# Layer 0's output gate as half-height tiles on half of two PSUM banks, with one buffer

## The chip, the cores and the metric

One NeuronCore of a Trainium2 chip runs the kernel. The metric is the device time of one execution in microseconds (us), the median of the runs shown. Engines: PE is TensorE (PEld its weight loads), DVE is VectorE, ACT is ScalarE, POOL is GpSimd, SP is SyncE, which issues all transfers.

## What is computed

The input x has shape (1, 256, 256, 64). Two residual layers follow each other, each a gated triangle product. Layer 0, which the change touches, is in the reference (mask and layer 1's own form left out):

```python
def _L0_conv_ref(z, mask, ...):            # z = group norm of x
    zn = _ln(z, ln_in_w, ln_in_b)
    a = m * sigmoid(zn @ w_ag + b_ag) * (zn @ w_ap + b_ap)
    b = m * sigmoid(zn @ w_bg + b_bg) * (zn @ w_bp + b_bp)
    p = jnp.einsum('bikc,bjkc->bijc', a, b)
    x = _ln(p, ln_out_w, ln_out_b) @ w_z + b_z
    g = sigmoid(zn @ w_g + b_g)
    return x * g

x = x + _L0_conv_ref(_gn(x), ...)
x = x + _L1_conv_ref(_gn(x), ...)
```

The change is about one line of it: g, the gate of the output.

## The kernel before, in words

**Layout.** The image's 256 x 256 positions of 64 channels are held as 64 groups (NG) of four rows (GR). A row is a 128 x 128 matrix: partition k holds channel k mod 64 of the even columns (k < 64) or of the odd columns (k >= 64), and the free axis counts 128 column pairs. A group is thus 128 x 512, one PSUM bank of fp32. The normalised input zn is kept in SBUF as two fp16 parts, high and low (`half(g, 0)`, `half(g, 1)`), and the weights likewise (`w_hi`, `w_lo`); a product of the two takes three matmuls, high x high, high x low and low x high.

**Weights.** The gate's weight matrix w_g is 64 x 64. So that one full-height matmul serves both column parities, it stands as a 128 x 128 block matrix with w_g in the upper left and lower right corner and zeros elsewhere (columns E_G to E_Z of `w_hi` and `w_lo`). The output of a row is then 128 column pairs x (64 even channels, 64 odd channels).

**Stages.** Load and transpose x; normalise it; four chunks of layer 0, each a projection (all rows, a quarter of the channels) and the einsum (`chunk`); layer 0's finish; the same for layer 1 with its own finish. In `project` the projection's units of eight rows alternate in layer 0 between two forms: a plain one with 24 full-height matmuls, and one with split rows, where the two 64-partition halves are separate matmuls of 64 x 128 weights and 64 x 64 moving data, written to two banks (48 for a unit).

**Layer 0's finish** (steps from 482 us to 656 us of the profile) is where the change lies. It runs 64 steps, written out by hand in each engine's own program, tied by semaphores; the order within an engine is the order of its code. For step g:
- VectorE (`finish_steps`, L1439) and GpSimd (L1068) each scale one half of p's tile of group g by the row norm (`pn_done`, `pn_done_p`). SyncE has loaded p in blocks of eight groups and x in slots of four, ahead.
- TensorE transposes that tile (L783, `tb_done`), then, for g from 4 on (AHEAD), waits for a sigmoid and makes the gate of group g: `project_gate`, twelve matmuls of 128 x 128 x 128 in fp16 (all matmuls of the helper `mm` show as L505). The gates of groups 0 to 3 were made ahead, during the last projection, in banks 0 to 3. The other gates go to bank 0 or 1 in turn, g % 2: two buffers.
- TensorE then makes the output product z of group g - 1: a bf16 matmul of 512 columns that sets the bias, and four fp32 products (eight matmul records). Then it transposes the new x of group g - 3 (L815, `x1tr_done`) into bank 2 or 3.
- ScalarE copies the transposed tile to SBUF (L1003, `pt_ready`), applies the sigmoid to the gate (L1008, `sg_done`) into one of four SBUF tiles, and scales the new x of group g - 4 to fp16 (L1016).
- VectorE multiplies z by the gate, called y here (L1448, `y_done`), makes the low part of the new x (L1462) and its statistics (L1454). GpSimd adds y to x (L1077, `xadd_done`). At steps 3, 6 and 9 VectorE also finishes a quarter of the row norms (`rstd_rows`, L1384 to L1387).

The wait ahead of the gate keeps its bank: with two buffers the gate of group g asks for the sigmoid of group g - 2:

```python
if AHEAD <= g < NG:
    pe.wait_ge(sg_done, g - 1)
    project_gate(g)
```

Of the kernel before, what the change touches and what calls it, by code (L numbers as in the profile page):

```python
# [34 lines left out]
CH = 64  # L35
P = 128
ROW = 2 * CH
GR = 4
# [13 lines left out]
AHEAD = 4  # L52
# [23 lines left out]
E_G = NQ * 2 * QW  # L76
# [20 lines left out]
def build(nc, x, mask, w0, w1, bias0, bias1, vecs, consts, norm_consts, spread, ones3, out):  # L97
# [5 lines left out]
    ACT = mybir.ActivationFunctionType  # L103
# [10 lines left out]
    with ctx:  # L114
        def sb(name, cols, dt=f32):
            return ctx.enter_context(nc.sbuf_tensor(name, [P, cols], dt))

        def sem(name):
            return ctx.enter_context(nc.semaphore(name))
# [18 lines left out]
        T = sb("T", 36)  # L138
        table_tmp = sb("table_tmp", 12)
        PS = ctx.enter_context(nc.psum_tensor("PS", [P, 8, BANK], f32))  # L140


        w_hi, w_lo = (EFF[:, 0:E_Z].bitcast(f16)[:, i * E_Z:(i + 1) * E_Z] for i in range(2))

        def half(g, i):

            return halves[:, ds(g * (2 * BANK) + i * BANK, BANK)]
# [72 lines left out]
        sg = [WK[:, 4 * BANK:5 * BANK], WK[:, 5 * BANK:6 * BANK], MS[:, 0:BANK], MS[:, BANK:2 * BANK]]  # L220
# [73 lines left out]
        g_done = sem("g_done")  # L294
        sg_done = sem("sg_done")
# [20 lines left out]
        def new_x_bank(g):  # L316

            return g % 2 + (0 if isinstance(g, int) and g >= NG - 2 else 2)
# [44 lines left out]
        def reached(eng, semaphore, value):  # L363

            if not isinstance(value, int) or value > 0:
                eng.wait_ge(semaphore, value)
# [136 lines left out]
        def _(pe):  # L503
            def mm(dst, lhsT, rhs, start=True, stop=True):
                return nc.tensor.matmul(dst, lhsT, rhs, start=start, stop=stop)  # L505
# [19 lines left out]
            for q in range(2):  # L525
                for h in range(2):
                    src = maskn.rearrange("p (h c q) -> p h q c", h=2, q=2)[:, h, q]
                    last = nc.tensor.transpose(PS[:, 7, (2 * q + h) * P:(2 * q + h + 1) * P], src, ident)
# [88 lines left out]
            for layer in range(2):  # L617
# [3 lines left out]
                def rows_times(bank, g, r, column):  # L621

                    dst = bank[:, r * ROW:(r + 1) * ROW]
                    hi, lo = (half(g, i)[:, r * P:(r + 1) * P] for i in range(2))
                    mm(dst, hi, w_hi[:, ds(column, ROW)], True, False)
                    mm(dst, hi, w_lo[:, ds(column, ROW)], False, False)
                    return mm(dst, lo, w_hi[:, ds(column, ROW)], False, True)
# [39 lines left out]
                        last.then_inc(proj_done[layer], 1)  # L667

                def project_gate(g):
                    if layer == 0:  # L670
                        for r in range(GR):
                            last = rows_times(PS[:, g if g < AHEAD else g % 2, :], g, r, E_G)
                        last.then_inc(g_done, 1)
                    else:
                        bank, hi, lo = PS[:, g % 4, :], w_hi[:, E_G:E_Z], w_lo[:, E_G:E_Z]
                        mm(bank, hi, half(g, 0), True, False)
                        mm(bank, lo, half(g, 0), False, False)
                        mm(bank, hi, half(g, 1), False, True).then_inc(gate1_done, 1)

                def chunk(q):  # L680
                    for n in range(AP, NP):
                        project(q, n)
                    if q < NQ - 1:
                        for n in range(AP):
                            project(q + 1, n)
                    else:
                        for g in range(AHEAD):

                            pe.wait_ge(prod_done[layer], q * NP + (NP - 3 + g // 2))
                            project_gate(g)  # L690
# [54 lines left out]
                if layer == 1:  # L745
# [5 lines left out]
                    for step in range(NG + 2):  # L751
                        g = step
# [6 lines left out]
                        g = step + 2  # L759
# [3 lines left out]
                        g = step - 2  # L763
                        if 0 <= g < NG:
                            pe.wait_ge(o_done, g + 1)
                            reached(pe, ob_ready, g - 1)
                            for r in range(GR):
                                last = nc.tensor.transpose(PS[:, 6 + g % 2, r * P:(r + 1) * P],  # L768
                                                           x1sum[:, g % 4, r:BANK:GR], ident)
# [6 lines left out]
                for step in range(NG + 3):  # L776
                    g = step
                    if g < NG:
                        pe.wait_ge(pn_done, g + 1)
                        pe.wait_ge(pn_done_p, g + 1)  # L780
                        reached(pe, pt_ready, g - 1)
                        for r in range(GR):
                            last = nc.tensor.transpose(PS[:, 4 + g % 2, r * P:(r + 1) * P], pn[:, g % 2, r, :], ident)  # L783
                        last.then_inc(tb_done, 1)
                    if AHEAD <= g < NG:

                        pe.wait_ge(sg_done, g - 1)
                        project_gate(g)
                    g = step - 1
                    if 0 <= g < NG:  # L790

                        pe.wait_ge(pt_ready, g + 1)
                        reached(pe, y_done, g - 1)
                        bank = PS[:, 6 + g % 2, :]
                        mm(bank, ONES3[:, :], BROW[:, :].unsqueeze(1).to_broadcast([P, GR, ROW]), True, False)
                        for r in range(GR):
                            last = mm(bank[:, r * P:(r + 1) * P], pt[:, g % 2, r * P:(r + 1) * P], w_out,
                                      False, r == GR - 1)
                        last.then_inc(z_done, 1)
                    g = step - 3  # L800
                    if 0 <= g < NG:

                        pe.wait_ge(xadd_done, g + 1)
                        if g < 2:

                            pe.wait_ge(sg_done, g + 3)
                        if g < NG - 2:

                            reached(pe, x1split_done, g - 1)
                        else:  # L810

                            pe.wait_ge(sg_done, NG)
                        for r in range(GR):
                            row = g * GR + r
                            last = nc.tensor.transpose(PS[:, new_x_bank(g), r * P:(r + 1) * P],  # L815
                                                       xb[:, row // HR % HS, row % HR, :], ident)
                        last.then_inc(x1tr_done, 1)
# [13 lines left out]
        def _(act):  # L831
# [63 lines left out]
            for layer in range(2):  # L895
# [99 lines left out]
                def finish_steps(g0, n_steps, lo):  # L995

                    for k in range(n_steps):
                        g = g0 + k
                        if lo[0] <= k < lo[1]:
                            act.wait_ge(tb_done, g + 1)  # L1000

                            reached(act, z_done, g - 1)
                            nc.scalar.activation(pt[:, k % 2], PS[:, 4 + k % 2, :], ACT.Copy).then_inc(pt_ready, 1)  # L1003
                            ahead = isinstance(g, int) and g < AHEAD
                            act.wait_ge(g_done, g + 1)

                            reached(act, xadd_done, g - 3)
                            nc.scalar.activation(sg[k % 4], PS[:, k if ahead else k % 2, :], ACT.Sigmoid,  # L1008
                                                 scale=T[:, 22:23]).then_inc(sg_done, 1)
                        if lo[2] <= k < lo[3]:  # L1010
                            h = g - 4

                            act.wait_ge(x1tr_done, h + 1)
                            act.wait_ge(bn_done, h + (1 + NG))
                            bank = new_x_bank(h) if isinstance(h, int) else 2 + k % 2
                            nc.scalar.activation(half(h, 0), PS[:, bank, :], ACT.Identity, scale=T[:, 25:26]  # L1016
                                                 ).then_inc(x1t_ready, 1)

                finish_steps(0, 16, (0, 16, 4, 16))
                with act.Fori(1, NG // 16) as i:  # L1020
                    finish_steps(i * 16, 16, (0, 16, 0, 16))
                finish_steps(NG, 4, (0, 0, 0, 4))
                root(NT + 3, T[:, 5:6], T[:, 4:5])
                root(NT + 4, T[:, 17:18], T[:, 16:17], ahead=False)
# [578 lines left out]
```

## Time and profile before

| what | us |
|---|---|
| median of 3 runs | 1078.99 |
| lowest and highest | 1077.98, 1082.49 |
| the profiled execution, its own time | 1081.22 |
| its span, first to last instruction | 1079.4 |

The profile shows one execution. Times in its rows count from the start of the span. An engine's busy time leaves out what it waits; matmuls are pipelined and their ends are modelled, so what a matmul costs is read from one start to the next start, not from its duration. The chain of waits is followed back from the last instruction, at each point to what released it, and says which work set the end.

### The profile page before, as it was taken

The page shows a single profiled execution, that of the slowest core. Times are in us where ns is not written, and L with a number is a line of the kernel's source. Part 1 is how long each engine was busy: PE and PEld are TensorE (multiplying, and loading weights), DVE is VectorE, ACT ScalarE, POOL GpSimd, SP SyncE. Part 2 cuts the span into 40 slices and gives each one's busy share as a digit, 9 for nine tenths or more (in the row PEclk, how much of TensorE's full clock was granted, in tenths as well). Part 3 has the DMA queues.
Part 4 walks back from the last instruction along what each step waited for, and adds up shares of the span by engine and source line. Part 5 has one row for each costly group of instructions (what it writes and reads, how often), then busy time and mean ns, then how long its engine had stood idle before and what let it go on. Part 6 is the DMA issues. An engine that isn't in the chain of part 4 may idle for free.

```text
span 1079.4 us, 38130 instructions
## 1 busy us (share of the span) xinstructions
PE 982.6 (91%) x15292; PEld 782.4 (72%) x15292; DVE 796.1 (74%) x1272; ACT 679.9 (63%) x1104; POOL 550.2 (51%) x480
## 2 busy tenths in 40 slices
PE   5689997699999999969999995999999999699997
PEld 5533443598888988968999994778878787555554
DVE  6836778776868768679888887756646565589997
ACT  5748775465656666565777763666848576546664
POOL 0002556781651907416777771663909467145553
PEclk9979999799999999989999997999999999899999
DMA  9900000002103021289999920003040220699994
GB/s 347 351 10 1 2 2 2 2 4 98 62 32 129 4 118 42 71 231 251 195 193 211 201 59 1 4 32 129 4 155 6 84 77 20 179 213 274 293 272 155
DMA packets 173205, 121.86 MB, mean 113 GB/s; under 512 B 69764, under 2 KB 152068, under 8 KB 173064
## 3 DMA queue, kind: packets, MB, share of 16 engines
q1 hardware_dynamic: 173064, 119.73, 41.2%
q8 instruction: 119, 1.95, 0.8%
q14 instruction: 22, 0.18, 0.1%
HBM read 69.38 MB, written 50.33 MB: 111 GB/s over the span
## 4 chain that ended last, share of the span: by engine, by line
PE 69%; DVE 12%; issue 9%; DMA 4%; POOL 2%; ACT 2%; SPq 1%; DVEq 1%; POOLq 0%; ACTq 0%
PE PS L505 61%; DVE WK L1411 4%; DMA AB<-x 3%; PE PS L783 3%; PE PS L815 2%; PE PS L592 2%; POOL XT_ALL L1033 1%; POOL AB L360 1%; DMA AB<-k_scratch 1%; PE PS L519 1%; DVE XT_ALL L1462 1%; DVE WK L1415 1%; ACT WK L913 1%; SPq L374 0%; DVE WK L1335 0%
## 5 line engine op out<-in xcount | busy, mean ns | idle before, releaser
L505 PE MATMUL PS<-EFF,XT_ALL 64*128 64x64 f16 (+1 forms) x10368 | 344.9, 201 | 9.0 <-POOL XT_ALL L1033 3.4
L505 PEld LDWEIGHTS PS<-EFF,XT_ALL 64*128 64x128 f16 (+1 forms) x10368 | 317.9, 97 | 41.9 <-issue 15.8
L505 PE MATMUL PS<-AB 64*128 64x128 bf16 (+2 forms) x2058 | 235.0, 281 | 20.6 <-DVE XT_ALL L1300 7.7
L505 PEld LDWEIGHTS PS<-AB 64*128 64x128 bf16 (+2 forms) x2058 | 197.0, 121 | 58.6 <-DVE XT_ALL L1300 14.5
L913 ACT ACTIVATE WK<-PS,T 128x512 f32<-128x512 f32 x256 | 174.4, 685 | 95.8 <-PE PS L505 84.3
L1097 POOL TENSOR_TENSOR AB<-WK,AB 128x512 f32 x128 | 145.2, 1165 | 110.5 <-ACT AB L923 109.7
L360 POOL TENSOR_TENSOR AB<-WK,MS 128x512 f32 x96 | 130.5, 1390 | 106.3 <-DVE WK L1335 106.2
L1033 POOL TENSOR_TENSOR XT_ALL<-AB,XT_ALL 128x512 f16<-128x512 f32 x60 | 70.9, 1187 | 137.7 <-DVE XT_ALL L1300 134.3
L1107 POOL TENSOR_TENSOR WK<-XT_ALL 128x512 f32 (+1 forms) x64 | 73.8, 1156 | 83.7 <-PE PS L768 58.2
L1343 DVE TENSOR_TENSOR WK<-PS,WK 128x512 f32<-128x512 f32 x128 | 85.7, 686 | 32.5 <-ACT WK L913 32.5
L1335 DVE TENSOR_TENSOR WK<-PS,WK 128x512 f32<-128x512 f32 x128 | 86.7, 689 | 30.9 <-ACT WK L913 25.2
L1359 DVE BATCH_NORM_STATS2 REC<-WK 128x512 f32 x64 | 44.4, 695 | 56.8 <-ACT WK L942 56.8
L964 ACT ACTIVATE WK<-PS,T 128x512 f32<-128x512 f32 x64 | 49.4, 777 | 50.7 <-PE PS L505 50.7
L1415 DVE SCALAR_TENSOR_TENSOR WK<-WK,T 128x512 f32<-128x512 f32 x64 | 76.1, 1189 | 6.7
L942 ACT ACTIVATE WK<-PS,T 128x512 f32<-128x512 f32 x64 | 44.1, 689 | 51.6 <-PE PS L505 51.6
L505 PE MATMUL PS<-XT_ALL,AB 128*128 128x512 f32 x128 | 75.3, 675 | 0.0
L873 ACT ACTIVATE XT_ALL<-PS,T,CF 128x512 f32<-128x512 f32 x64 | 49.8, 778 | 34.9 <-PE PS L505 34.3
L949 ACT ACTIVATE WK<-PS 128x512 f32<-128x512 f32 x64 | 41.1, 643 | 47.2 <-PE PS L505 45.6
L505 PEld LDWEIGHTS PS<-EFF,WK 128*128 128x128 f32 x512 | 68.5, 194 | 1.8
L505 PE MATMUL PS<-AB,EFF 128*128 128x512 f32 x128 | 66.8, 607 | 2.3 <-DMA AB<-k_scratch 2.3
L1068 POOL TENSOR_TENSOR WK<-AB,S 128x256 f32<-128x256 f32 x64 | 50.4, 788 | 36.2 <-DVE S L1387 35.6
L505 PE MATMUL PS<-EFF,WK 128*128 128x128 f32 x512 | 68.5, 277 | 0.0
(193 smaller groups left out, 1530.3 us busy)
## 6 DMA issues: line engine op xcount, KB each, us to landing
AB<-x SPq DMA_DIRECT2D x64, 512.0 KB, 7.1
p_scratch<-WK SPq DMA_DIRECT2D x32, 512.0 KB, 2.6
k_scratch<-WK SPq DMA_DIRECT2D x64, 256.0 KB, 2.2
AB<-k_scratch SPq DMA_DIRECT2D x32, 512.0 KB, 10.5
out<-AB SPq DMA_DIRECT2D x16, 1024.0 KB, 9.0
AB<-p_scratch SPq DMA_DIRECT2D x29, 512.0 KB, 7.9
AB<-p_scratch SPq DMA_DIRECT2D x2, 640.0 KB, 5.8
AB<-spread SPq DMA_DIRECT2D x1, 896.0 KB
```

The costliest lines, as they stand in the source:

```text
L360: return eng.tensor_tensor(ab[:, :, :, ds(n4 * (4 * PR) + u * PR, PR)], sig[:, u], rows.unsqueeze(2).to_broadcast([P, 2, 2 * CHUNK, PR]), ...
L505: return nc.tensor.matmul(dst, lhsT, rhs, start=start, stop=stop)
L873: nc.scalar.activation(XT[:, n * GR:(n + 1) * GR, :].rearrange("p r n -> p (r n)"), cs_bank(n), ACT.Identity, bias=T[:, 15:16], scale=CF[: ...
L913: nc.scalar.activation(tile, unit(layer, u)[:, :, 0:2 * CHUNK, :], ACT.Sigmoid, scale=T[:, 22:23] if layer == 0 else T[:, 28:29]).then_inc ...
L964: nc.scalar.activation(gate1[:, k % 4], PS[:, k % 4, :], ACT.Sigmoid, bias=T[:, 32:33], scale=T[:, 28:29]).then_inc(gate1_ready, 1)
L1033: nc.gpsimd.tensor_tensor(half(n, 1), zn[:, n % 8], half(n, 0), ALU.subtract).then_inc(lo_done, 1)
L1068: nc.gpsimd.tensor_tensor(dst[:, 1], src[:, 1, :, u * GR:(u + 1) * GR, :], rs.to_broadcast([P, CH // 2, GR, 2]), ALU.mult).then_inc(pn_don ...
L1097: nc.gpsimd.tensor_tensor(ab_rows(ab_lo, n8, u), sig1[:, u], ab_rows(ab_hi, n8, u), ALU.subtract).then_inc(ablo_done, 1)
L1107: nc.gpsimd.tensor_tensor(x1sum[:, k % 4], half(g, 0), half(g, 1), ALU.add).then_inc(x1sum_done, 1)
L1335: V.tensor_tensor(gate, lin, gate, ALU.mult).then_inc(prod_done[0], 1)
L1343: V.tensor_tensor(gate, lin, gate, ALU.mult).then_inc(prod_done[1], 1)
L1415: V.scalar_tensor_tensor(x1sum[:, k % 4], x1sum[:, k % 4], col(24), gate1[:, k % 4], ALU.mult, ALU.add).then_inc(o_done, 1)
```

## The change

For the gates of groups 4 to 63 of layer 0, each row's three full-height matmuls become six: for each of the two partition halves q (even and odd columns) three matmuls with 64 rows of weights and a 64 x 64 block of w_g as moving data. Half q goes to bank q, four rows side by side in its first 256 columns. As a gate now fills half of both banks, there is one buffer, and the wait asks for the sigmoid of the group just before. The sigmoid reads the two half banks in the order row, half, channel, and writes what it wrote before. The first four gates, the weights and all transfers are unchanged.

```diff
                 def project_gate(g):
-                    if layer == 0:
+                    if layer == 0 and g < AHEAD:
                         for r in range(GR):
-                            last = rows_times(PS[:, g if g < AHEAD else g % 2, :], g, r, E_G)
+                            last = rows_times(PS[:, g, :], g, r, E_G)
+                        last.then_inc(g_done, 1)
+                    elif layer == 0:
+                        for r in range(GR):
+                            hi, lo = (half(g, i)[:, r * P:(r + 1) * P] for i in range(2))
+                            for i, (x, w) in enumerate(((hi, w_hi), (hi, w_lo), (lo, w_hi))):
+                                for q in range(2):
+                                    rows = slice(q * CH, (q + 1) * CH)
+                                    last = mm(PS[:, q, r * CH:(r + 1) * CH], x[rows, :],
+                                              w[rows, E_G + q * CH:E_G + (q + 1) * CH], i == 0, i == 2)
                         last.then_inc(g_done, 1)
...
-                        pe.wait_ge(sg_done, g - 1)
+                        pe.wait_ge(sg_done, g)
                         project_gate(g)
...
-                            nc.scalar.activation(sg[k % 4], PS[:, k if ahead else k % 2, :], ACT.Sigmoid,
-                                                 scale=T[:, 22:23]).then_inc(sg_done, 1)
+                            if ahead:
+                                nc.scalar.activation(sg[k % 4], PS[:, k, :], ACT.Sigmoid,
+                                                     scale=T[:, 22:23]).then_inc(sg_done, 1)
+                            else:
+                                nc.scalar.activation(sg[k % 4].rearrange("p (r q c) -> p r q c", r=GR, q=2),
+                                                     PS[:, 0:2, 0:GR * CH].rearrange("p q (r c) -> p r q c", r=GR),
+                                                     ACT.Sigmoid, scale=T[:, 22:23]).then_inc(sg_done, 1)
```

## Rows read from the trace of the kernel before

**Rows 1.** The page: busy time of each engine, and the chain's shares by engine.
```profile
PE 982.6 (91%) x15292; PEld 782.4 (72%) x15292; DVE 796.1 (74%) x1272; ACT 679.9 (63%) x1104; POOL 550.2 (51%) x480
...
PE 69%; DVE 12%; issue 9%; DMA 4%; POOL 2%; ACT 2%; SPq 1%; DVEq 1%; POOLq 0%; ACTq 0%
```

**Rows 2.** Windows, the finish: length, busy PE PEld DVE ACT POOL, clock, DMA share, GB/s.
```profile
540.00:565.00 25.00, 25.00 (x273) 24.64 (x272) 21.96 (x38) 17.87 (x29) 19.33 (x20) 1.00 0.96 204
```

**Rows 3.** Chain of waits, first and last of 53 like pieces: start, length, what.
```profile
512.84 1.78 PE PS L505 x21
...
650.64 1.79 PE PS L505 x21
```

**Rows 4.** Timeline, one step of the finish: start, length, engine, line, operation, idle before.
```profile
570.30 0.69 DVE L1448 TENSOR_TENSOR MS<-PS,MS 128x512 f32<-128x512 f32 x1 [0.32 <-PE PS L505]
...
570.98 0.83 PE L505 MATMUL PS<-EFF,XT_ALL 128*128 128x128 f16 x12
571.08 1.27 POOL L1077 TENSOR_TENSOR AB<-AB,MS 128x512 f32<-128x512 f32 x1 [0.62 <-DVE MS L1448]
571.18 0.60 ACT L1003 ACTIVATE WK<-PS 128x512 f32<-128x512 f32 x1 [0.64 <-PE PS L783]
...
571.65 0.38 PE L505 MATMUL PS<-BROW,ONES 128*128 128x512 bf16 x1
...
571.86 1.05 PE L505 MATMUL PS<-EFF,WK 128*128 128x128 f32 x8
571.93 0.69 ACT L1008 ACTIVATE WK<-PS,T 128x512 f32<-128x512 f32 x1 [0.15 <-PE PS L505]
572.18 0.45 DVE L1439 TENSOR_TENSOR WK<-AB,S 128x256 f32<-128x256 f32 x1
...
572.75 0.60 PE L815 MATMUL PS<-CF,AB 128*128 128x128 f32 x4
...
573.19 0.60 PE L783 MATMUL PS<-CF,WK 128*128 128x128 f32 x4
...
573.63 0.83 PE L505 MATMUL PS<-EFF,XT_ALL 128*128 128x128 f16 x12
...
575.61 0.69 DVE L1448 TENSOR_TENSOR WK<-PS,WK 128x512 f32<-128x512 f32 x1 [0.27 <-PE PS L505]
```

**Rows 5.** Timeline of PEld, layer 0's projection: blocks of weight loads, split and plain units.
```profile
281.91 0.76 PEld L505 LDWEIGHTS PS<-EFF,XT_ALL 64*128 64x128 f16 x48
...
282.72 1.34 PEld L505 LDWEIGHTS PS<-EFF,XT_ALL 128*128 128x128 f16 x24
...
290.92 0.10 PEld L505 LDWEIGHTS PS<-EFF,XT_ALL 64*128 64x128 f16 x2
...
308.95 0.76 PEld L505 LDWEIGHTS PS<-EFF,XT_ALL 64*128 64x128 f16 x48
```

**Rows 6.** Chain of waits in the finish's first steps: start, length, what.
```profile
501.15 1.79 PE PS L505 x21
...
502.97 0.69 DVE MS L1448
...
504.92 0.37 DVE WK L1439
505.29 0.87 DVE S L1384
...
509.54 0.66 PE PS L783 x4
```

**Rows 7.** Groups by line, ScalarE's two sigmoids: count, busy us, mean ns of one.
```profile
L913 ACT ACTIVATE WK<-PS,T 128x512 f32<-128x512 f32 x256 | 174.4, 685 | 95.8 <-PE PS L505 84.3 <-POOL AB L360 3.7 <-DVE MS L1357 3.6
...
L1008 ACT ACTIVATE WK<-PS,T 128x512 f32<-128x512 f32 x32 | 22.0, 687 | 2.4 <-PE PS L505 0.5
```

**Rows 8.** Windows, four us of the finish with little DMA (columns as rows 2).
```profile
584.00:588.00 4.00, 4.00 (x49) 3.92 (x48) 3.74 (x7) 2.71 (x5) 3.05 (x3) 1.00 0.08 17
```

**Rows 9.** Windows, after the finish, ahead of layer 1's projection (columns as rows 2).
```profile
675.00:685.00 10.00, 8.92 (x250) 7.75 (x252) 7.12 (x18) 4.32 (x8) 2.19 (x2) 0.79 0.01 2
```

## The prediction

> **What bounds the kernel now.** I read the page first, then the windows of layer 0's finish, the chain of waits, one step of the timeline, and last the two places where the kernel already shows the new operations.
>
> TensorE is busy 91% of the span and holds 69% of the chain that ended last [rows 1]. That is a mean over stages, so the stage decides: in 25 us of the finish TensorE is busy all 25, at the full clock (1.00, the 2.4 GHz level), against 22 us for VectorE, 18 for ScalarE and 19 for GpSimd [rows 2]. The chain is a run of the same piece, 21 matmuls of the helper line between the transposes; 53 of them stand between 512.84 and 650.64, so one step of four rows takes 137.80 / 52 = 2.65 us [rows 3]. The matmul starts of one step give it term by term [rows 4]: gate 570.98 to 571.65, 0.67; bias 0.21; output product (z) 0.89; transposes of the new x 0.44; transposes of the normalised tile 0.44. The sum is 2.65 with nothing idle, so in this stage a shorter gate shortens the step until something else ends last.
>
> Next behind TensorE is VectorE. Where its own chain of work shows it unbroken, y at 502.97 to the end of its half of the normalised tile at 505.29, a round takes 2.32 us [rows 6]. A loop through both engines spans two steps: y starts 570.30 and the half tile behind it is done at 572.63, which is 2.33 (in it GpSimd's sum, 571.08 to 572.35, which the half tile meets); its transposes start 573.19, gate and z follow, and the y of that z starts 575.61, which is 2.42 [rows 4]. The 0.56 between is mostly spare. With 0.11 off the gate, as worked out below, and 0.1 for the hand-over, an estimate, the loop forces (2.33 + 2.42 - 0.11 + 0.1) / 2 = 2.37 us per step. So 2.37 is as far down as these let a step go with the new gate.
>
> **The change, part by part.**
>
> *Matmuls.* Twelve full-height matmuls per group go, 0.67 / 12 = 56 ns each [rows 4]. In come 24 of half height and half width, with 24 weight loads for 12. TensorE's rows of before show this very form: layer 0's projection alternates a unit of 48 such tiles with a unit of 24 full ones, on TensorE without a gap. A block of 48 loads spans 0.76 us from first start to last end, and its first pair 0.10, so 23 steps from pair to pair take 0.66: 29 ns a pair, 14.5 ns a tile [rows 5]. Two halves do run side by side. Twelve pairs are 0.35 us.
>
> *Switches.* The same blocks price what a pair's rate leaves out. Twelve periods of 48 + 24 take 308.95 - 281.91 = 27.04, so 2.253 each [rows 5]; less 24 x 56 ns = 1.344 and 24 x 29 ns = 0.696, 0.213 us is left for going into the half-height form and out of it, some 0.107 each way. The finish today has none of these: from fp32 transposes to the fp16 gate to the bias the starts follow each other without extra [rows 4]. The new gate has both ways in every step: 0.35 + 0.21 = 0.56 against 0.67, a saving of 0.11 us.
> The Trainium skill, "TensorEngine Tiling (Array Packing)", Overview (Theoretical Speedup), promises up to 2x where a dimension is at most 64; by that alone the gate would take 0.335 and save 0.335. The same page, Key Properties, says that changing the tiling mode drains the engine, and the 0.213 us left in each period agree. I go by the blocks.
> The two ends: nothing in the finish shows a switch between fp32 transposes and half tiles. If the way out hides under the bias matmul, which streams for 0.21, the saving is 0.22. If the way in waits for the transposes' last matmul, which lasts 0.27 (four in 0.60 to the last one's end, 0.11 apart) where an fp16 one lasts 0.22 (twelve in 0.83), it is 0.05 longer and the saving 0.06. I take the blocks' 0.11, the nearest rows: the same tiles, between the same fp16 forms on at least one side.
>
> *One buffer.* The wait ahead of the gate now asks for the sigmoid of the group before, not of the one before that. Behind it in TensorE's queue stand the gate, bias and z of the last group, the new x transposes and the next transposes; ScalarE's next sigmoid, VectorE's y and GpSimd's sum wait for those. I cost it at nothing. From the last matmul start of one gate to the first of the next lie 573.63 - 571.65 = 1.98 us of other TensorE work, which stay. In them the sigmoid starts at 571.93 and takes 0.69, done at 572.62, 1.0 us early [rows 4]. The gate gets 0.11 faster but the copy ahead of the sigmoid (571.18 to 571.78) doesn't, so the sigmoid starts up to 0.11 later after its gate; 0.9 is still spare. If that cover went, each us of lateness would be a us per step.
>
> *Sigmoid's view.* It now reads two half banks in a four-part view. The projection's sigmoid reads two banks in such a view at 685 ns a call, this one reads a plain bank at 687 [rows 7]: no change, and 0.9 us of cover.
>
> *Transfers.* None is added or moved, and SP's and GpSimd's queues keep their order; loads start earlier with the steps they wait for. DMA is not the bound: in 584 to 588 us its share is 0.08, everything asked for having landed while TensorE ran on [rows 8]. Half a loop, 8 steps or 21.2 us, would become 20.3, still longer than the transfers with that gap of some 4 us taken out.
>
> *How many gates count.* Sixty groups change. Gates 10 to 63 run in one unbroken TensorE chain from 509.54 [rows 3, 6]: 54. Gate 7 is on the chain ahead of VectorE's stretch (501.15, then y at 502.97); gates 8 and 9 stand beside VectorE's rows of reciprocals (505.29 on) and bring nothing [rows 6]. Gates 4 to 6 lie before a like stretch, and I count none. So 55 x 0.11 = 6.05 us. The profiled execution took 1081.22 (span 1079.4, 1.8 around it), so 1075.2; the median of the runs is 1078.99, 2.23 lower, so 1072.9.
>
> *After the finish* nothing is touched, but everything comes 6 us earlier. TensorE waits for small VectorE work there and its clock falls; in 675 to 685 the granted clock is 0.79, that is 4.2 us at the 1.2 GHz level and the rest at 2.4 [rows 9]. How much busy work meets the low level may shift; from that row I allow 1.5 us either way.
>
> **The rivals.**
>
> *Switches cost nothing here.* Then the gate is 0.35, a step 2.33, at VectorE's 2.32: 55 x 0.32 = 17.6, so 1061.4. For it: bias and transposes are long enough to hide a weight load. Against it: the projection's full tiles hide their loads too and still show the 0.213. Chance 0.09.
>
> *The tiles do not pair: slower.* Place: the 24 matmuls of the gate. A half-width tile streams half as long as a full one, 28 ns; alone, 24 x 28 = 0.67, plus 0.21, is 0.88, and 55 x 0.21 = 11.6 more brings 1090.6. It turns slower from (0.67 - 0.21) / 24 = 19 ns a tile. Against it: 14.5 ns in the projection, with the same heights, widths, and two banks. Chance 0.06.
> The Trainium skill, "TensorE: Matmul & The Clock Gate", section on 56 against 53.3 ns, has a floor of about 25 ns from start to start however small the matmul. If it held for every tile, the gate would take 0.60 + 0.21 and the time would be about 1086.7, 55 x 0.14 = 7.7 more; the blocks' 14.5 ns say that pairs escape it.
>
> *The one buffer binds.* If the sigmoid comes over 0.9 us later than today's rows have it, TensorE waits for it in each step. From 0.9 + 0.11 = 1.01 us on the change costs more than it gives; at 1.1 us it is 55 x 0.09 = 5 us more, 1084. Against it: ScalarE is idle 7 of 25 us [rows 2]. Chance 0.05.
>
> *The gain is not there* though the tiles are as priced, because a wait in VectorE or GpSimd comes up at 2.54 that the rows don't show, or the way in is dearer than my end: 1075.7 to 1079. Chance 0.10. That the tiles aren't built as the diff says I leave out: they are plain slices.
>
> **How the numbers follow.** The forecast has 0.70. With 1067.2 (the way out hidden, 55 x 0.215 = 11.8) and 1075.7 (the dear way in) as its ends and 1.5 us for the clock, the range is 1067.5 to 1077.5; outside are the free switches, the slow cases and part of the lost gain. A measurement can tell about 0.5%, 5.4 us, from no change; my 6.05 lies just above it, so the forecast's 0.70 splits 0.45 faster, 0.25 same. With 0.09 faster from free switches and some of the rest: faster 0.56, same 0.36, slower 0.08.
>
> **What would show it.** Right: steps of 2.54 in the chain; pieces of 33 matmuls in place of 21; from the first gate matmul to the bias 0.56; loads in 12 pairs 29 ns apart, with some 0.1 before and after; TensorE still without idle time; 720 more matmuls on the page. Wrong: TensorE waiting for the sigmoid or for VectorE's half tile before its transposes; half tiles over 19 ns apart; a gate of 0.35 with the step at 2.33.

## The result, and the profile after

The changed kernel takes 1075.92 us (median of 20 runs, 1071.81 to 1079.8), the kernel before 1081.25 (20 runs): a ratio of 0.9954, with a 95% interval of 0.9943 to 0.9964. By the ratio that is about 5.0 us less, 3.9 to 6.2; the forecast was 6.05 less. The range, 1067.5 to 1077.5, holds the time. The change is clear of the noise but small: 0.46%, just under the half per cent that the prediction took as the least that can be told from no change. It had given 0.56 to "faster" and 0.36 to "same".

The page of the changed kernel's profiled execution, and a window of the finish that answers to [rows 2] (same columns):

```profile
PE 972.7 (91%) x16012; PEld 761.7 (71%) x16012; DVE 795.8 (74%) x1272; ACT 679.3 (63%) x1104; POOL 550.2 (51%) x480
```

```profile
540.00:565.00 25.00, 25.00 (x410) 22.59 (x408) 22.96 (x40) 18.17 (x30) 19.85 (x21) 1.00 0.93 220
```

TensorE has the 720 matmuls more, is still busy all of 25 us at the full clock, and VectorE, ScalarE and GpSimd are each a little fuller than in [rows 2], as the same work comes in shorter steps. The chain of waits of the changed kernel's finish, which answers to [rows 3] and to the TensorE rows of [rows 6]:

```profile
497.19 1.68 PE PS L505 x33
...
506.11 1.67 PE PS L505 x33
508.66 1.67 PE PS L505 x33
...
640.91 1.68 PE PS L505 x33
```

From 506.11 to 640.91 lie 53 steps: 2.543 us each against 2.650. The pieces have 33 matmuls in place of 21. From 497.19 to 506.11, gate 7 to gate 10, VectorE's rows of reciprocals still end last, as before. One step of the timeline, which answers to [rows 4], and behind it, from the kernel before, the weight loads (PEld) of the gate that starts at 570.98:

```profile
571.64 0.60 PE L792 MATMUL PS<-CF,WK 128*128 128x128 f32 x4
...
572.17 0.41 PEld L505 LDWEIGHTS PS<-EFF,XT_ALL 64*128 64x128 f16 x24 [0.17 <-issue]
572.17 0.52 PE L505 MATMUL PS<-EFF,XT_ALL 64*128 64x64 f16 x24
...
572.28 0.60 ACT L1012 ACTIVATE WK<-PS 128x512 f32<-128x512 f32 x1 [0.65 <-PE PS L792]
572.62 0.10 PEld L505 LDWEIGHTS PS<-BROW,ONES 128*128 128x128 bf16 x1
572.63 0.39 PE L505 MATMUL PS<-BROW,ONES 128*128 128x512 bf16 x1
...
572.77 0.68 ACT L1021 ACTIVATE WK<-PS,T 128x512 f32<-128x512 f32 x1
572.86 1.05 PE L505 MATMUL PS<-EFF,WK 128*128 128x128 f32 x8
...
573.75 0.60 PE L824 MATMUL PS<-CF,AB 128*128 128x128 f32 x4
...
574.18 0.60 PE L792 MATMUL PS<-CF,WK 128*128 128x128 f32 x4
...
574.72 0.52 PE L505 MATMUL PS<-EFF,XT_ALL 64*128 64x64 f16 x24
```

```profile
570.87 0.77 PEld L505 LDWEIGHTS PS<-EFF,XT_ALL 128*128 128x128 f16 x12
```

Read the starts. The transposes start at 571.64 and the gate at 572.17, 0.53 later; before it was 0.44. That 0.09 to 0.10 is the way into the half-height form: the weight load and the first matmul both start at 572.17, after 0.17 in which no load runs, where before the first load started at 570.87, while the transposes still ran. The tiles and the way out take 572.17 to 572.63, 0.46. With 0.10 that is 0.56 for the gate against 0.67. Read to the nanosecond, the way in is 96 ns, the tiles and the way out are 456, and the bias behind them is 11 ns longer (227 to the next start against 216): 563 against 670 for all of it, so 0.107 us of each step is gone, which is what the chain's steps say. The two halves of a pair start 3 to 4 ns apart, the pairs 29 ns, 36 after the first. The sigmoid (L1021) runs from 572.77 to 573.45, 1.27 us ahead of the next gate at 574.72, and TensorE waits for it nowhere.

**What the two profiles as a whole can't tell.** The span after is 1070.0, 9.4 less, which is more than the runs give. Two chain rows cut the finish out: its first transposes (482.46 before, 478.57 after) and the first statistics behind it (657.82 and 647.98). So the finish took 175.36 and 169.41: 5.95 less. Another 3.9 us were gained ahead of the finish and 0.4 lost behind it, in stages that the change doesn't touch. Of the 3.9, some 2.6 come from 60 to 80 us, where the changed kernel's profiled execution met a higher granted clock. The rows that cut the finish out, and the windows of that stretch, before first each time (columns of the windows as [rows 2]):

```profile
482.46 1.94 PE PS L783 x8
...
657.82 1.89 DVE T L1152
```

```profile
478.57 1.94 PE PS L792 x8
...
647.98 1.89 DVE T L1166
```

```profile
60.00:80.00 20.00, 20.00 (x93) 8.28 (x93) 4.55 (x16) 10.85 (x16) 0.00 (x0) 0.79 0.04 14
```

```profile
60.00:80.00 20.00, 20.00 (x114) 8.54 (x113) 6.87 (x26) 13.29 (x20) 0.00 (x0) 0.93 0.04 14
```

At 0.79 TensorE, busy all the time, did 93 matmuls, at 0.93 it did 114. For what follows I therefore read the finish by its two chain rows, beside the runs.

### The profile page after: what moved, and what is told of

The parts are those of the page before. It is cut to its first block, busy times and chain, and to the rows that moved or that the text cites. A ratio compares the mean times of both kernels' runs of the same rounds, so it can differ in the third digit from the quotient of the medians.

```text
span 1070.0 us, 39570 instructions
## 1 busy us (share of the span) xinstructions
PE 972.7 (91%) x16012; PEld 761.7 (71%) x16012; DVE 795.8 (74%) x1272; ACT 679.3 (63%) x1104; POOL 550.2 (51%) x480
## 4 chain that ended last, share of the span: by engine, by line
PE 69%; DVE 12%; issue 9%; DMA 4%; POOL 2%; ACT 2%; SPq 1%; DVEq 1%; POOLq 0%; ACTq 0%
PE PS L505 61%; DVE WK L1425 4%; DMA AB<-x 3%; PE PS L792 3%; PE PS L824 2%; PE PS L592 2%; POOL AB L360 1%; POOL XT_ALL L1047 1%; DMA AB<-k_scratch 1%; PE PS L519 1%; DVE XT_ALL L1476 1%; SPq L374 1%; DVE WK L1429 1%; ACT WK L922 1%; DVE WK L1349 0%
## 5 line engine op out<-in xcount | busy, mean ns | idle before, releaser
L505 PE MATMUL PS<-EFF,XT_ALL 64*128 64x64 f16 (+1 forms) x11088 | 325.4, 199 | 9.1 <-POOL XT_ALL L1047 3.5
L505 PEld LDWEIGHTS PS<-EFF,XT_ALL 64*128 64x128 f16 (+1 forms) x11088 | 296.1, 96 | 51.2 <-issue 25.6
L505 PE MATMUL PS<-XT_ALL,AB 128*128 128x512 f32 x128 | 73.0, 655 | 0.0
L1368 DVE TENSOR_TENSOR S<-S,WK 128x512 f32<-128x512 f32 x64 | 44.5, 696 | 32.0 <-ACT WK L958 31.1
```

## The experiments

The parts to be told apart are the pairs, the switches of form and the one buffer. The rivals: the 0.1 us ahead of the new gate is its closer wait; tiles cost 14.5 ns in any order; the 0.2 us belongs to each group of tiles and not to the switch; switches are hidden beside fp32 work.

**One buffer alone** (full-height gates):

```diff
-  last = rows_times(PS[:, g if g < AHEAD else g % 2, :], g, r, E_G)
+  last = rows_times(PS[:, g if g < AHEAD else 0, :], g, r, E_G)
...
-  pe.wait_ge(sg_done, g - 1)
+  pe.wait_ge(sg_done, g)
```

(and the sigmoid reads bank 0). 

> The kernel before with one buffer alone: full-height gates, all in bank 0, each waiting for the sigmoid of the group just before. My theory (the change's gain is 12 pairs of tiles at 29 ns in place of 12 matmuls at 56 ns, less 0.21 us for the two switches of form; the wait costs nothing as the sigmoid is done some 0.9 us early): steps of 2.65 us as before, gate 0.67, time within 0.3% of before. Rival (the 0.1 us ahead of the new gate is the closer wait, not the switch of form): steps of 2.75, time 5 to 6 us above before.

Measured: ratio 0.9990, 0.9976 to 1.0003. Its chain of waits:

```profile
556.80 1.78 PE PS L505 x21
558.57 0.44 PE PS L815 x4
559.01 0.44 PE PS L783 x4
559.45 1.78 PE PS L505 x21
```

Steps of 2.65 and a finish of 175.32. The closer wait costs nothing; the 0.1 us ahead of the new gate is not the wait.

**The tiles in another order,** in the changed kernel: all twelve of the upper half, then all twelve of the lower.

```diff
-  for r in range(GR):
...
-      for i, (x, w) in enumerate(((hi, w_hi), (hi, w_lo), (lo, w_hi))):
-          for q in range(2):
...
+  for q in range(2):
...
+      for r in range(GR):
...
+          for i, (x, w) in enumerate(((hi, w_hi), (hi, w_lo), (lo, w_hi))):
               last = mm(PS[:, q, r * CH:(r + 1) * CH], x[rows, :],
                         w[rows, E_G + q * CH:E_G + (q + 1) * CH], i == 0, i == 2)
```

> The changed kernel with the same 24 half-height tiles in another order: first all 12 of the upper half, then all 12 of the lower half, so that neighbours share their rows of the array. My theory (two halves must alternate to run side by side): a tile alone takes half of 56 ns, 28 ns, the gate 24 x 0.028 + 0.21 = 0.88, steps of 2.85 to 2.87, about 12 us above before and 17 above the changed kernel. Rival (a tile of half width costs 14.5 ns in any order): steps of 2.54 and the time of the changed kernel.

Measured: ratio 1.0064, 1.0050 to 1.0079, and a finish of 183.08, 7.7 us over before (the same two rows cut it out in every run). The chain's gates and the starts of one gate in the timeline:

```profile
556.40 1.92 PE PS L505 x33
...
559.19 1.92 PE PS L505 x33
```

```profile
561.91 0.77 PE L505 MATMUL PS<-EFF,XT_ALL 64*128 64x64 f16 x24
562.62 0.39 PE L505 MATMUL PS<-BROW,ONES 128*128 128x512 bf16 x1
```

Steps of 2.79: slower than before, so the order is what makes the tiles cheap, and the rival with 14.5 ns in any order falls. But my price was too high as well: tiles and way out take 0.71, not 24 x 28 ns + 0.1 = 0.77. The starts in the trace say why (us, the first sixteen of the gate):

```
561.914 561.952 561.981 562.010 562.040 562.069 562.098 562.127
562.156 562.165 562.185 562.203 562.215 562.232 562.244 562.261
```

They fall into two rows, in each of which the second start comes 38 ns after the first and every further one 29 to 30 after: one from 561.914 to 562.244, twelve starts, the other from 562.165 on. The trace doesn't name the half, but by the code these are the upper and the lower half. So tiles of one half go 29 ns apart, and the lower half's first ones run beside the upper half's last three, which is why the gate costs less than 24 tiles in a row. The Trainium skill, "TensorE: Matmul & The Clock Gate", section on 56 against 53.3 ns, has a floor of about 25 ns from start to start. Within one half of the array the 29 ns agree with it; between the two halves, which start 3 to 4 ns apart in the changed kernel, the measurement decides against it.

**The switch by itself,** in the kernel before:

```diff
+  if g >= AHEAD:
+      mm(PS[:, g % 2, 0:CH], half(g, 0)[0:CH, 0:P], w_hi[0:CH, E_G:E_G + CH])
   for r in range(GR):
       last = rows_times(...)
```

> The kernel before with one half-height, half-width tile ahead of each gate of groups 4 to 63 (its output is overwritten by the gate): the two switches of form by themselves, at the place where the change has one of them. My theory: 0.21 for the switches and 0.03 for the tile, steps of 2.88, 54 x 0.23 = 12.6 us above before. Rival (a switch next to fp32 transposes is hidden under them): steps of 2.68 to 2.78, 2 to 7 us above before.

Measured: ratio 1.0097, 1.0078 to 1.0115 (8.4 to 12.5 us), and a finish of 188.50, 13.1 over before.

```profile
557.36 2.02 PE PS L505 x22
559.38 0.44 PE PS L817 x4
559.81 0.44 PE PS L785 x4
560.25 2.02 PE PS L505 x22
```

Steps of 2.89, 0.24 for one tile and two switches. The way in stands next to fp32 transposes here, as in the change, and is not hidden; the price that I took from the projection holds. The 13.1 us of the one profiled finish lie a little above what the runs give.

**Two groups at once,** so that the switches come once in two steps:

```diff
-  mm(PS[:, q, r * CH:(r + 1) * CH], ...)
+  mm(PS[:, q, (g % 2 * GR + r) * CH:(g % 2 * GR + r + 1) * CH], ...)
...
-  if AHEAD <= g < NG:
+  if AHEAD <= g < NG and g % 2 == 0:
       pe.wait_ge(sg_done, g)
       project_gate(g)
+      project_gate(g + 1)
```

(and the sigmoid waits for both and reads its half). 

> The changed kernel with the gates of two groups made together in every second step, the second in the other half of the two banks; the sigmoids wait for both. So the switches of form come once in two steps. My theory: two steps take 2 x 1.98 + 0.55 + 0.35 + 0.01 = 4.87 us, 2.435 a step against 2.54, and 54 x 0.107 = 5.8 us below the changed kernel, unless VectorE (2.32 a round) ends last in the short steps. Rival (the 0.2 us belongs to each group of tiles, as its wait or its new bank, not to the switch): 2.54 a step and no gain.

Measured: ratio to before 0.9941, 0.9927 to 0.9956, and a finish of 169.50, the changed kernel's. Two steps of its chain, and who held the transposes up in 520 to 640 us:

```profile
555.11 0.66 PE PS L792 x4
555.77 2.02 PE PS L505 x57
557.79 0.44 PE PS L825 x4
558.23 0.44 PE PS L792 x4
558.66 1.11 PE PS L505 x9
559.77 0.44 PE PS L825 x4
560.21 0.66 PE PS L792 x4
560.86 2.02 PE PS L505 x57
```

```profile
PEld PS L792 <- DVE WK L1454: 5.4, 23, 0.2
```

The pair of gates with its bias and product takes 2.02, where a single one took 1.67 and none takes 1.11: 0.91 for two against 0.56 for one, so the second costs its tiles alone, 0.35, and comes without switches, as I said. But the two steps take 5.09, not 4.87. In every second one the transposes wait 0.22 for VectorE's half tile (0.66 in place of 0.44; the last row is the wait, 23 times 0.2). The saving became a wait: no gain, for another reason than the rival's.

**Two groups, the product first:** on top of the last edit, z of the group before goes ahead of the pair, and ScalarE scales the new x (`high`) ahead of the sigmoid in even steps.

```diff
   last.then_inc(z_done, 1)
+  g = step
+  if AHEAD <= g < NG and g % 2 == 0:
+      pe.wait_ge(sg_done, g)
+      project_gate(g)
+      project_gate(g + 1)
...
   nc.scalar.activation(pt[:, k % 2], PS[:, 4 + k % 2, :], ACT.Copy).then_inc(pt_ready, 1)
+  if lo[2] <= k < lo[3] and k % 2 == 0:
+      high()
```

> The two-group kernel with two things moved: TensorE makes the output product of the group before ahead of the pair of gates, and in even steps ScalarE scales the new x before it waits for the gates. If the two-group kernel gained nothing because TensorE waits for VectorE's half of the tile in every second step (the long gate stands in the loop z, y, half tile, transposes), that wait goes: two steps take 4.87 us, 2.435 a step, about 6 us below the changed kernel, 11 to 12 below before. Rival (the switch of form is paid per group or VectorE has no room at all): 2.54 a step and the changed kernel's time.

Measured: 1073.53 us, ratio to before 0.9914, 0.9894 to 0.9933, the fastest version here that does all the work; a finish of 166.76, 2.65 us below the changed kernel's. The chain, first and last of 26 pairs of gates, and two rows between:

```profile
514.21 1.91 PE PS L505 x57
...
561.07 0.59 PE PS L826 x4
...
639.14 1.91 PE PS L505 x57
```

25 periods take 124.93, so 2.499 a step: better than 2.543 and 2.545, but not 2.435. Two steps take 5.00, 0.13 over the forecast of 4.87. Some 0.05 of that is the way out, which now leads to fp32 transposes and costs 0.15 there (0.59 for them against 0.44) in place of 0.11. The other 0.08 is VectorE: single periods take between 4.92, which is TensorE's own work, and 5.11, where the transposes wait for the half tile. VectorE's window, and its half tile in the same 25 us:

```profile
540.00:565.00 25.00, 25.00 (x412) 23.29 (x410) 24.11 (x41) 18.25 (x30) 19.95 (x21) 1.00 0.83 194
```

```profile
L1461 DVE TENSOR_TENSOR WK<-AB,S 128x256 f32<-128x256 f32 x10 | 5.6, 557 | 0.0
```

VectorE is busy 24.1 of 25 us, and its half tile takes 557 ns on average, where the mean of the kernel before in these 25 us is 474.

**The same with short statistics,** to see whether VectorE's round is the bound:

```diff
-  V.bn_stats(REC[:, ds(h * 6, 6)], PS[:, bank, :])
+  V.bn_stats(REC[:, ds(h * 6, 6)], PS[:, bank, 0:CH])
```

> The last kernel with VectorE's statistics of the new x in the finish taken over 64 of its 512 columns (the rest of that work is left out), some 0.5 us less for VectorE in each step. If VectorE's round is what holds the last kernel at 2.50 us a step, where TensorE's own work is 4.93 in two steps, steps fall to 2.465 and the finish from 166.8 to about 165 us, and no half tile is waited for. Rival (TensorE's loop through GpSimd's sum or through ScalarE): steps stay at 2.50.

Measured, with one run of each: 1072.47 us beside 1081.08, and a finish of 163.02 (about 165 expected). Its chain, first and last of 27 pairs:

```profile
510.91 1.91 PE PS L505 x57
...
638.74 1.91 PE PS L505 x57
```

26 periods in 127.83 us, 2.458 a step, TensorE's own 4.92 for two. With less work for VectorE the transposes wait for it no longer, so it was VectorE's round that kept the version before above TensorE's own pace. The statistics now cover 64 of 512 columns; the rest of that work is left out.

**The change once more,** beside the z-first version on the same chip. 

> The changed kernel once more, beside the last one on the same chip. From its steps (2.543 against 2.650, 55 gates on the chain) my theory expects 5.9 us less than before, ratio 0.9945; the runs of the result gave 0.9954. Rival (some of the gain is given back after the finish): 4 us or less, ratio 0.996 or more.

Measured: ratio 0.9945, 0.9928 to 0.9962, 6.0 us less than before, and a finish of 169.49, 5.87 less. Its trace shows nothing given back; the interval alone would not exclude the rival's bound of 0.996.

## Why the prediction was right, and where it was not

*The bound.* TensorE set the step before, and sets it after; no other engine came up at 2.543.

*The gate.* Forecast 0.56, measured 0.10 + 0.46 = 0.56, and both terms were right: the pairs go 29 ns apart, and the switches are what is left. That the switch is a cost of its own the experiment with one tile shows, 0.24; that the pairs need the alternating order, the other order. The dear way in, which the prediction allowed next to fp32 transposes, did not come: 96 ns. Only the sign was put wrongly: from the first gate matmul to the bias it is 0.46, as the way in lies ahead of that matmul. The Trainium skill, "TensorEngine Tiling (Array Packing)", Key Properties, has the engine drain at a change of tiling mode; the 0.17 us without a weight load ahead of each new gate agrees. The same page's Overview (Theoretical Speedup) has up to two-fold speed; the tiles alone come near it (29 against 56 ns a pair), the gate as a whole (0.56 against 0.67) does not.

*One buffer.* It costs nothing, shown by itself. In the changed kernel the sigmoid is done 1.27 us ahead of the next gate, where the prediction counted on 0.9. (Its 1.98 us of other work run from the bias's start, not from the gate's last matmul start; as the step less the gate they are right.)

*The gates that count.* 55, as forecast. Gate 4 stands on the chain too (491.69 before, 487.71 after) but brings nothing: from it to gate 7 are 9.46 us before and 9.48 after. From gate 7 (501.15 before, 497.19 after) to the end of the last piece (652.43 and 642.59) it is 151.28 against 145.40, 5.88 less; ahead of gate 7 the finish gained 0.07.

*The sum.* 6.05 forecast, 5.95 and 5.87 in the finish of two profiled executions, 5.0 and 6.0 by the runs with about 1.1 and 1.8 either way. The time itself was forecast as 1072.9 and came out 3.0 higher. Most of that is not the change: the prediction started from a median of three runs, 1078.99, and the median of twenty is 1081.25, 2.3 higher. That the range still held the time, 1.6 us below its upper end, owes something to luck. Its lower end does not follow from its own terms either: 1067.2 less 1.5 is 1065.7.

*What missed.* The rival of tiles that do not pair was priced too high: 11.6 us more than before, where the other order costs 7.7, because the halves still overlap at the seam. The allowance for the clock, 1.5 us, was too small and looked only behind the finish: the two profiled executions differ by 3.9 us ahead of it, and single runs of the changed kernel lie 8 us apart. And VectorE's round, 2.32 from the finish's early chain and 2.37 with the loop, is too low where steps are dense: in the z-first version VectorE keeps the mean step at 2.50, above TensorE's own 2.46. It did not matter at 2.543; it could have for the rival with free switches, which was put at 2.33 a step.

## What to carry to other kernels

Half-height tiles on TensorE pay for the way in and the way out each time, some 0.2 us here, and a pair saves 27 ns against a full matmul; by these numbers fewer than eight pairs between two switches would lose, an estimate. Price them by a stretch that alternates both forms, and put as many tiles as the buffers hold between two switches. Alternate the halves instruction by instruction. A saving on the bound engine lasts only as long as the loop it stands in has room: where the long step held up the next engine, moving the work out of that loop gave what fewer switches alone did not.

## What was not expected of the hardware

The weight load and the first matmul of a new form start together, on the way in (both 572.17) and on the way out (572.62 and 572.63). In the kernel before the load starts ahead: 570.87 for the gate whose first matmul starts at 570.98. After a switch nothing is loaded in advance here.

The spread of the runs goes with the granted clock. Of the changed kernel's 20 runs, the six with a mean granted clock of 0.958 or 0.959 took 1078.4 to 1079.8 us, the two with 0.968 took 1071.8 and 1072.3; between them the tie is looser (1075.19 at 0.966 and at 0.962). The finish itself is the same to 0.1 us in two executions (169.41 and 169.49). What the clock does in the stages around it can be worth more than this change, so a change of half a per cent is read from its own stage first.

VectorE's half tiles take 557 ns on average in the dense version because some of them meet GpSimd's own half tile (L1090). Two of them from its timeline:

```profile
560.33 0.41 DVE L1461 TENSOR_TENSOR WK<-AB,S 128x256 f32<-128x256 f32 x1
560.42 0.80 POOL L1090 TENSOR_TENSOR WK<-AB,S 128x256 f32<-128x256 f32 x1
...
565.23 0.61 POOL L1090 TENSOR_TENSOR WK<-AB,S 128x256 f32<-128x256 f32 x1
565.40 0.72 DVE L1461 TENSOR_TENSOR WK<-AB,S 128x256 f32<-128x256 f32 x1
```

The first starts before GpSimd's and takes 0.41 us; the second starts behind it and ends 0.28 after GpSimd's end. Of the 50 between 515 and 640 us, 15 take 0.72 to 0.87 us: all of them started while GpSimd's half tile ran, 21 to 177 ns behind its start, and all ended 0.28 after its end. The other 35 take 0.41 to 0.51; three of them started 13 to 22 ns behind GpSimd's, the rest did not start beside it. That ties the long ones to GpSimd; no run moved GpSimd's work to show it by itself.
